# A routed-expert kernel: the tile loops written out, and every second tile loaded by a transposing DMA

### What does this kernel compute?

```python
x = x + tanh(g_xattn[0]) * xattn(layernorm(x), ctx, Wq, bq, Wk, bk)
# ffn(layernorm(x)), H = 512, I = 352, E = 8, TOPK = 2:
shared  = (sigmoid(flat @ shared_gate.T) * (flat @ shared_up.T)) @ shared_down.T
weights = softmax(flat @ router_w.T)
top_w, top_idx = top_k(weights, 2)          # comb: top_w put back at top_idx
ge = einsum('nh,eih->nei', bf16(flat), bf16(w_gate))
ue = einsum('nh,eih->nei', bf16(flat), bf16(w_up))
de = einsum('nei,ehi->neh', sigmoid(ge) * ue, bf16(w_down))
routed = (comb[:, :, None] * de).sum(axis=1)
x = x + tanh(g_ffn[0]) * (flat + shared + routed)
```

### What does the change do?

Six things change. The loops over tiles on all five engines that take part are written out, so that tile numbers are constants; TensorE reads the expert word of the next four tiles one step ahead. GpSimd's copy of the destinations into a second buffer, and a small addition beside it, go. Odd tiles are loaded by `dma_start_transpose` straight into xTt, already transposed, and their destination and weight by a second, small load into xm; TensorE has no `rows_in` for them and VectorE no copy. Even tiles stay as they were, with one buffer xTb in place of two. Rows of xg grow from 258 to 264 words, and GpSimd clears the added words. SyncE waits, before its first tile, also for the shared expert's down products of the first three batches, whose memory xTt uses.

```diff
-    ROW = N // 2 + 2
+    ROW = N // 2 + 8
...
             def load_tile(u, slot_, free):
                 if free is not None:
                     sp.wait_ge(s["xev"], free)
-                row = sp.value_load(erow[0:1, bass.ds(u, 1)], min_val=0, max_val=E * REG)
-                sp.dma_start(xt[:, slot_, :], xg[bass.ds(row, P), :]).then_inc(s_xl[slot_], 16)
+                row = sp.value_load(erow[0:1, u:u + 1], min_val=0, max_val=E * REG)
+                if slot_ % 2 == 0:
+                    sp.dma_start(xt[:, slot_ // 2, :], xg[bass.ds(row, P), :]).then_inc(s_xl[slot_], 16)
+                    return
+                if free is not None:
+                    sp.wait_ge(s["cgu"], free)
+                sp.dma_start_transpose(xTt[:, slot_ // 2], xg_rows[bass.ds(row, P), 0:N]).then_inc(s_xl[slot_], 16)
+                sp.dma_start(xm[:, slot_ // 2, :], xg[bass.ds(row, P), DST:DST + META]).then_inc(s_ml[slot_ // 2], 16)
...
-            with sp.Fori(1, QN) as q:
-                for r in range(SLOTS):
-                    load_tile(SLOTS * q + r, r, SLOTS * q + r - SLOTS + 1)
-            for u in range(SLOTS * QN, NE):
+            for u in range(SLOTS, NE):
                 load_tile(u, u % SLOTS, u - SLOTS + 1)
...
-                nc.gpsimd.tensor_copy(desti[:, r:r + 1], dest[:, bass.ds(u, 1)]).then_inc(s["didx"], 1)
-                pool.wait_ge(s["didx"], u + 1)
-                nc.gpsimd.tensor_tensor(carrier[:], half[:], half[:], ALU.add)
...
-            def wide(u, v, e):
+            def wide(u, r, q, e):
...
-                pe.wait_ge(s["xev"], u + 1)
+                v = r % 2
+                rows = xTt[:, r // 2] if v else xTb
+                if v:
+                    pe.wait_ge(s_xl[r], 16 * (q + 1))
+                else:
+                    pe.wait_ge(s["xev"], u + 1)
...
-                if not known or u + 1 < NE:
+                if r % 2 and (u + 1 < NE):
                     rows_in(u + 1, (r + 1) % SLOTS, q + 1 if r == SLOTS - 1 else q)
...
-            with pe.Fori(2, QN) as q:
-                ids = experts(q)
-                for r in range(SLOTS):
-                    step(q, r, ids)
...
+            ids = experts(0)
+            for u in range(NE + 3):
+                q, r = divmod(u, SLOTS)
+                if r == SLOTS - 1 and u + 1 < NE + 3:
+                    coming = experts(q + 1)
+                step(q, r, ids)
+                if r == SLOTS - 1:
+                    ids = coming
...
-            def rows_out(u, r):
-                dve.wait_ge(s["cxt"], u + 1)
+            def rows_out(u, r, q):
+                if r % 2:
+                    dve.wait_ge(s_ml[r // 2], 16 * (q + 1))
+                    V.tensor_tensor(dest[:, u:u + 1], xm[:, r // 2, 0:1], again[:, u:u + 1], ALU.max)
+                    V.tensor_copy(wt[:, u:u + 1], xm[:, r // 2, 1:2]).then_inc(s["xev"], 1)
+                    return
+                dve.wait_ge(s["cxt"], HALF * q + r // 2 + 1)
...
```

More of the change, by code:

```diff
@@ L37, in at_least @@
 def at_least(eng, sem, n):
-    if not isinstance(n, int) or n > 0:
+    if n > 0:
         eng.wait_ge(sem, n)
@@ L53, in gated_block @@
     TOK = TT * P
-    ROW = N // 2 + 2
+    ROW = N // 2 + 8
     DST, WT = N // 2, N // 2 + 1
+    META = 2
     GU = 2 * I + E
@@ L59, in gated_block @@
     SLOTS = 4
-    QN = NE // SLOTS
     NQ = (NE + 2) // SLOTS + 1
@@ L69, in gated_block @@
     xg = nc.dram_tensor("xg", (E * REG + P, ROW), U32, kind="Internal").ap()
+    xg_rows = xg.bitcast(BF16)
     z = nc.dram_tensor("z", (TOP * TOK + NE * P, N), BF16, kind="Internal").ap()
@@ L125, in gated_block @@
         slot = sb("slot", [P, TOP, LT], U32)
-        carrier = sb("carrier", [P, LT])
         cnt = sb("cnt", [P, E])
@@ L140, in gated_block @@
         wt = sb("wt", [P, NE], U32)
-        desti = sb("desti", [P, SLOTS], U32)
         lnb = [sb(f"lnb{c}", [P, LT, ROW], U32) for c in range(TOP)]
@@ L191, in gated_block @@
         assert zb_end <= w_end
-        (xt, xTb, hrow), x_end = place((
-            ("xt", [P, SLOTS, ROW], U32), ("xTb", [P, 2, NT, P], BF16), ("hrow", [P, 2, IT * P], BF16)), held)
+        HALF = SLOTS // 2
+        (xt, xm, hrow, xTb), x_end = place((
+            ("xt", [P, HALF, ROW], U32), ("xm", [P, HALF, META], U32), ("hrow", [P, 2, IT * P], BF16),
+            ("xTb", [P, NT, P], BF16)), held)
+        (xTt,), xTt_end = place((("xTt", [P, HALF, NT, P], BF16),), top + LT * last_b * N * 2)
+        assert xTt_end <= za_end
         assert x_end <= _end
@@ L202, in gated_block @@
             ("big", [P, max(NE, TT), E], F32), ("big2", [P, NE, E], F32), ("limit", [P, NE], F32), ("over", [P, NE], F32)),
-            held + SLOTS * ROW * 4)
+            held + HALF * (ROW + META) * 4)
         assert big_end <= _end
-        xtb = xt[:].rearrange("p s r -> p (s r)").bitcast(BF16).rearrange("p (s r) -> p s r", s=SLOTS)
+        xtb = xt[:].rearrange("p s r -> p (s r)").bitcast(BF16).rearrange("p (s r) -> p s r", s=HALF)
         lnb_rows = [v[:].rearrange("p j r -> p (j r)").bitcast(BF16).rearrange("p (j r) -> p j r", j=LT)[:, :, 0:N] for v in lnb]
@@ L215, in gated_block @@
             "xmm x1 base lgcopy lgT lgshift rexp pick order weight rank place placed scat rowsb rowsb2 sgate sup sigd hid hhi hlo dm shared "
-            "sent packed xT_in padrows padout tabs cxt xev cgu csig ch ct cev cy yev dchain pchain hot didx zsum comb outd").split()}
+            "sent packed xT_in padrows padout tabs cxt xev cgu csig ch ct cev cy yev dchain pchain rowpads hot zsum comb outd").split()}
         s_xl = [sem(f"xt_in{i}") for i in range(SLOTS)]
+        s_ml = [sem(f"xm_in{i}") for i in range(HALF)]
         s_yd = [sem(f"y_out{i}") for i in range(SLOTS)]
@@ L290, in _ @@
             sp.wait_ge(s["t2"], TT)
+            sp.wait_ge(s["dm"], LT * last_b)
             def load_tile(u, slot_, free):
@@ L364, in _ @@
             nc.gpsimd.memset(padr[:], 0).then_inc(s["padrows"], 1)
+            for c in range(TOP):
+                nc.gpsimd.memset(lnb[c][:, :, WT + 1:ROW], 0).then_inc(s["rowpads"], 1)
             chain = [0]
@@ L426, in scatter @@
             def scatter(b, c):
+                if b == 0 and c == 0:
+                    pool.wait_ge(s["rowpads"], TOP)
                 pool.wait_ge(s["order"], TOP * (b + 1))
@@ L479, in _, with send @@
             scatter(last_b, 1)
-            def send(u, r, q):
+            def send(u, r):
                 pool.wait_ge(s["yev"], u + 1)
[L483 to L489, removed]
-                nc.gpsimd.tensor_copy(desti[:, r:r + 1], dest[:, bass.ds(u, 1)]).then_inc(s["didx"], 1)
-                pool.wait_ge(s["didx"], u + 1)
-                nc.gpsimd.tensor_tensor(carrier[:], half[:], half[:], ALU.add)
                 nc.gpsimd.indirect_dma_start(
-                    out=z, out_offset=bass.IndirectOffsetOnAxis(ap=desti[:, r:r + 1], axis=0),
+                    out=z, out_offset=bass.IndirectOffsetOnAxis(ap=dest[:, u:u + 1], axis=0),
                     in_=ysb[:, r, :], in_offset=None).then_inc(s_yd[r], 16)
-            for r in range(SLOTS):
[L499 to L504, removed]
+            for u in range(NE):
+                send(u, u % SLOTS)
         @block.tensor
@@ L753, in experts @@
             def experts(q):
-                w = pe.value_load(epack_i[0:1, bass.ds(q, 1)], min_val=0, max_val=E ** (2 * SLOTS - 1) - 1)
+                w = pe.value_load(epack_i[0:1, q:q + 1], min_val=0, max_val=E ** (2 * SLOTS - 1) - 1)
                 return [(w // E ** i) % E for i in range(2 * SLOTS - 1)]
@@ L759, in rows_in @@
                 pe.wait_ge(s_xl[r], 16 * (q + 1))
-                at_least(pe, s["xev"], u)
+                at_least(pe, s["xev"], u - 1)
                 for k in range(NT):
-                    mm = pe.transpose(bankXT[:, k * P:(k + 1) * P], xtb[:, r, k * P:(k + 1) * P], identb[:])
+                    mm = pe.transpose(bankXT[:, k * P:(k + 1) * P], xtb[:, r // 2, k * P:(k + 1) * P], identb[:])
                 mm.then_inc(s["cxt"], 1)
-            def wide(u, v, e):
-                if isinstance(u, int) and u == 1:
+            def wide(u, r, q, e):
+                if u == 1:
                     pe.wait_ge(s["hid"], IT * NB)
-                pe.wait_ge(s["xev"], u + 1)
+                v = r % 2
[4 more added lines that the diff above has]
+                    pe.wait_ge(s["xev"], u + 1)
                 at_least(pe, s["ch"], u - 1)
@@ L771, in wide @@
                     for k in range(NT):
-                        mm = pe.matmul(bank[2 * v + half_][:, 0:I], xTb[:, v, k, :], wgu(k, bass.ds(e, 1), half_ * I, I),
+                        mm = pe.matmul(bank[2 * v + half_][:, 0:I], rows[:, k, :], wgu(k, bass.ds(e, 1), half_ * I, I),
                                        start=(k == 0), stop=(k == NT - 1))
@@ L783, in narrow @@
             def narrow(u, v, e):
-                if isinstance(u, int) and u == 0:
+                if u == 0:
```

(51 more changed lines are left out.)

### What does the profiler show before the change?

One profiled execution on the slowest core, in us unless ns is written; L12 is line 12 of the kernel. 1 busy time (PEld: TensorE's weight loads), 2 busy tenths in 40 slices (PEclk: granted clock), 3 DMA queues, 4 the chain that ended last, 5 costly groups with the idle time before them and its releaser, 6 DMA issues.

```text
span 318.6 us, 6145 instructions
## 1 busy us (share of the span) xinstructions
PE 295.3 (93%) x1595; PEld 208.9 (66%) x1608; DVE 212.9 (67%) x580; ACT 132.7 (42%) x236; POOL 156.2 (49%) x235
## 2 busy tenths in 40 slices
PE   8588779999999999999999999899999999999990
PEld 3346567787777767777887787666566666665730
DVE  0659778568764548776874787577677677676093
ACT  2346358822566842642823732243333433433000
POOL 3804996284930383194178173055565655566200
PEclk9979979999999999999999999999999999999997
DMA  7999499411152011002983992333434333339498
GB/s 240 353 228 287 95 209 215 182 69 66 66 164 103 0 68 66 0 2 31 210 190 87 205 205 70 100 101 105 130 99 119 112 99 107 124 86 317 149 379 323
DMA packets 30484, 45.90 MB, mean 144 GB/s; under 512 B 2880, under 2 KB 20032, under 8 KB 30464
## 3 DMA queue, kind: packets, MB, share of 16 engines
q1 hardware_dynamic: 19888, 27.66, 28.8%
q0 software_dynamic: 10432, 17.99, 24.1%
q10 hardware_dynamic: 144, 0.00, 0.0%
HBM read 39.58 MB, written 14.72 MB: 170 GB/s over the span
## 4 chain that ended last, share of the span: by engine, by line
PE 72%; issue 9%; DVE 7%; POOL 6%; ACT 2%; DMA 2%; DVEq 0%; SPq 0%; POOLq 0%; ACTq 0%
PE bank L772 15%; PE bank L515 12%; PE bank L516 11%; PE bank L517 11%; PE bank L789 8%; POOL xg L434 5%; PE bank L510 4%; PE bank L527 4%; PE bank L762 3%; PE bank L780 2%; PE bank L650 1%; DMA xg<-lnb,slot 1%; DVE acc L1474 1%; POOL hT_lo L423 1%; DVE prob L1109 1%
## 5 line engine op out<-in xcount | busy, mean ns | idle before, releaser
L1045 ACT ACTIVATE sigc<-bank 128x352 f32<-128x352 f32 x39 | 18.1, 464 | 55.0 <-PE bank L772 55.0
L494 POOL DMA_INDIRECT z<-ysb,desti x36 | 36.5, 1013 | 8.6 <-issue 8.3
L434 POOL DMA_INDIRECT xg<-lnb,slot x32 | 31.7, 991 | 9.9 <-issue 7.3
L772 PE MATMUL bank<-wgu_lo,xTb 128*128 x156 | 36.0, 313 | 0.0
L772 PE MATMUL bank<-wgu_hi,xTb 128*128 x156 | 36.0, 313 | 0.0
L1438 DVE TENSOR_TENSOR hrow<-sigc,bank 128x352 bf16<-128x352 f32 x39 | 20.3, 521 | 23.0 <-ACT sigc L1045 22.2
L1444 DVE TENSOR_SCALAR ysb<-bank,wt 128x512 bf16<-128x512 f32 x39 | 29.2, 748 | 3.6 <-PE bank L789 2.7
L515 PE MATMUL bank<-lnT_hi,sgu_lo 128*128 128x512 f32 (+2 forms) x72 | 29.6, 411 | 1.7 <-DVE lnT_lo L1146 1.7
L789 PE MATMUL bank<-wd_sb,hTb 128*128 (+1 forms) x106 | 29.4, 380 | 0.7 <-issue 0.2
L517 PE MATMUL bank<-lnT_hi,sgu_hi 128*128 128x512 f32 (+2 forms) x72 | 28.4, 394 | 0.0
L516 PE MATMUL bank<-lnT_lo,sgu_hi 128*128 128x512 f32 (+2 forms) x72 | 28.4, 394 | 0.0
(11 more groups left out here) (190 smaller groups left out, 687.4 us busy)
## 6 DMA issues: line engine op xcount, KB each, us to landing
xt<-xg SPq DMA_DIRECT2D x39, 129.0 KB
xT_raw<-xT SPq DMA_DIRECT2D x4, 1024.0 KB, 7.2
acc<-x SPq DMA_DIRECT2D x4, 1024.0 KB, 9.4
out<-acc SPq DMA_DIRECT2D x16, 256.0 KB, 4.0
wgu_lo<-wguT POOLq DMA_DIRECT2D x2, 1408.0 KB, 13.5
wgu_hi<-wguT POOLq DMA_DIRECT2D x2, 1408.0 KB, 13.8
cx<-ctxT SPq DMA_DIRECT2D x4, 512.0 KB, 3.7
wd_sb<-wdT POOLq DMA_DIRECT2D x2, 1024.0 KB, 10.8
```

The source lines that it names most:

```text
L434: nc.gpsimd.indirect_dma_start(out=xg, out_offset=bass.IndirectOffsetOnAxis(ap=slot[:, c, j:j + 1], axis=0), in_=lnb[c][:, j, :], in_offse ...
L494: nc.gpsimd.indirect_dma_start(out=z, out_offset=bass.IndirectOffsetOnAxis(ap=desti[:, r:r + 1], axis=0), in_=ysb[:, r, :], in_offset=None ...
L772: mm = pe.matmul(bank[2 * v + half_][:, 0:I], xTb[:, v, k, :], wgu(k, bass.ds(e, 1), half_ * I, I), start=(k == 0), stop=(k == NT - 1))
L1045: act.activation(sigc[:, v, :], bank[2 * v][:, 0:I], ACT.Sigmoid).then_inc(s["csig"], 1)
```

### What were the times without the change?

| | before |
|---|---|
| median of 3 runs (lowest to highest) | 319.14 us (317.94 to 322.13) |
| profiled execution, its own time | 320.33 us |
| its span in the profile | 318.6 us |
| PE (TensorE) busy | 295.3 us, 93% of the span |
| DVE (VectorE) busy | 212.9 us, 67% |
| POOL (GpSimd) busy | 156.2 us, 49% |
| ACT (ScalarE) busy | 132.7 us, 42% |
| DMA | 45.90 MB, mean 144 GB/s |

### What did the forecast say?

The prediction took TensorE to bound the kernel where the change acts. From 319.1 us it took 3.1 us for the written-out loops and 4.2 us for the lost transposes, giving 311.8 us, range 308 to 327.

### Faster or slower?

| | before | after |
|---|---|---|
| median of 13 runs each (lowest to highest) | 319.14 us (317.53 to 322.13) | 315.99 us (313.75 to 317.77) |
| profiled execution, its own time / span | 320.33 / 318.6 us | 316.65 / 314.8 us |
| last scatter into xg landed (end of its piece in the chain) | 197.09 us | 198.68 us |
| from there to the gate and up products of tile 8 | 22.58 us | 22.60 us |
| from there to the gate and up products of tile 38 | 92.94 us | 87.92 us |

What follows compares the result with a forecast made beforehand.

Steps and rivals of the forecast that it cites:

- the price of a written-out head of a group: Start of a group of four tiles, written out, expert word still to be read: 2.34 us, against 2.78 us at a new loop round.
- That TensorE bounds the tiles: In the tile loop the chain of waits runs through TensorE's matmuls from tile to tile, hardly anything between, 2.23 us apart.
- The worth of the written-out loops: In the tile loop seven rounds lose their branch: 7 x (2.78 - 2.34) = 3.1 us, all on the path.
- The transposes: Nineteen odd tiles lose four transposes that hold TensorE 0.22 us: 19 x 0.22 = 4.2 us, on the path.
- What lies behind the tiles: After the last tile's products: the sum 319.1 - 3.1 - 4.2 us has no term for this stage.
- The way to a slower kernel: Transposing loads don't keep up: 5.2 us each, 19 pairs cost 1.5 us more each, about 340 us; slower by over 2%: 0.22.

### Why the prediction had the direction and twice the size

The forecast was 311.8 us from 319.1 us: 3.1 us for seven loop rounds that lose their branch and 4.2 us for nineteen odd tiles that lose their transposes. Measured were 315.99 us, a gain of 3.6 us (2.7 to 4.5). The main cause: the tiles gave 5.2 us and not 7.3 us (93.05 to 87.87 us from the last scatter's landing to the gate and up products of the last tile), and the stage behind them gave some of that back, about 1 us over all kernels with transposing loads. Three steps of the sum failed, by about 1 us each: the price of a written-out head of a group, the worth of the transposes at the first five tiles, and the stage behind the tiles, which it took as fixed. The range of 308 to 327 us held the result, but an outcome within 2% had been given 0.28 and a gain of over 2% 0.50.

- **That TensorE bounds the tiles: right.** It is busy 93% of the span before and after, and the odd tiles came 0.22 us faster each in the steady part, as forecast: four tiles took 8.94 us with plain loads and 8.51 us with every second one transposed, both with the expert word's read out of the way, and (8.94 - 8.51) / 2 = 0.22.
- **The worth of the written-out loops: mis-sized.** Forecast were 7 x (2.78 - 2.34) = 3.1 us; with the loops alone written out the tiles took 91.05 us in place of 93.05 us, 2.0 us. The step that failed is the 2.34 us for a written-out group head. It was read off one place, tile 4, right at the start; why that one is shorter was not tried. From tile 11 on a written-out head took 2.40 to 2.53 us with the loops alone written out (2.44 us in the mean) and 2.27 to 2.58 us after the whole change (2.47 us), since the read of the next expert word, which stayed in the code, stops TensorE for some 0.2 us. The row for it stood in the same chain of the kernel before, from tile 35 to the written-out tile 36, 2.44 us (283.35 to 285.79):

```profile
283.35 1.19 PE bank L772 x8
...
285.79 1.19 PE bank L772 x8
```

By that row the loops are worth 7 x (2.78 - 2.44) = 2.4 us. Of that 0.2 us went at the start, where tile 8's products came after 22.8 us with the loops written out and after 22.6 us before. With the read moved behind the down products the head vanished (2.24 us throughout) and the loops were worth 3.7 us.
- **The transposes: right for 14 of 19 tiles.** They gave 3.2 us of 4.2 us. The 14 in the steady part paid in full, 14 x 0.22 = 3.1 us; the first five paid 0.2 us in place of 1.1 us. There SyncE issues its loads one after the other and a transposing load holds it 1.2 to 1.3 us, a plain one 0.35 us, so that the first tiles come later. With tiles 0 and 2 asked for by ScalarE, 0.3 us came back; with that and the moved read tile 8's products came 0.5 us earlier than with the moved read alone (21.78 against 22.29 us). So SyncE's issuing is shown for a third to a half of the 0.9 us missing there; the rest stays open.
- **What lies behind the tiles: left out.** The sum took it as fixed. In seven profiles with transposing loads and the early load of z it took 28.2 to 30.1 us, mean 29.4; in five without, 28.1 to 28.9, mean 28.4. The two profiles of the kernel after itself have 28.2 and 29.75 us, so the size for it alone is uncertain. Of the 1 us, 0.6 us pass before the second half of z is asked for and 0.4 us behind that. The second half of z can only be asked for when the last tiles' scatters have landed, and these run in the DMA engines with the load of the first half. With that load put off, VectorE no longer waited for a scatter, but the time rose to 320.15 us; and the kernel before has such waits too. That the collision causes the 1 us is not shown, and its cause stays open.
- **The balance.** 5.2 us less 1 us is 4.2 us, inside the measured 2.7 to 4.5 us. The stage ahead of the tiles is not in it: with the same granted clock in its first 50 us it ended at nearly the same time before and after (0.90: 198.83 and 198.68 us; 0.93: 197.09 and 196.64 us). Nor are the wide rows: alone they measured 1.0015 (0.9981 to 1.0049).
- **The way to a slower kernel: not taken.** It supposed a transposing load of 5.2 us; it took 2.8 us from issue to landing, against 2.2 us for the plain load of a tile. The Trainium skill, page "Advanced Engine Details and Errata", section "X-Bar Transpose (TRN2)", says that such transfers are as fast as regular ones. By landing the trace nearly agrees, but not by issue, 1.23 us against 0.34 us on SyncE (medians).
- **Branches.** A loop head cost 0.34 us more than a written-out one (2.78 against 2.44 us). The Trainium skill, same page, section "Control Flow Timing", gives about 0.1 us for a compare and branch. The trace shows three times that per round, but a round also counts on and forms the place of the expert word in a register, and no run here takes these apart.

### What carries over to other kernels?

Where an engine is never idle, price each instruction of its sequencer that is left in the loop and not only the one that is taken out; read the price from the full pipeline and in more than one place. Try a register's read in another place: here it cost some 0.2 us behind the gate and up products and nothing behind the down products. When a stage gets shorter, look at who issues its first transfers and at what the stage behind it shares with its end.

### What did the runs show of the hardware that was not expected?

- A transposing load of 128 x 512 bf16 held SyncE 1.23 us per issue (median; 1.21 to 2.03 us over all kernels), a plain load of the same tile 0.34 us, while the landing differed by 0.6 us only (2.8 against 2.2 us).
- Moving one register read by six matmuls took four tiles from 8.72 to 8.51 us.
- After TensorE had stood for 3.7 us, the granted clock was 0.50 from 200 to 205 us, and a tile's gate and up products took 2.19 us in place of 1.19 us.
- Ahead of the tiles the granted clock differs between executions of one program, and the landing of the last scatter goes with it: 192.74 us with a mean clock of 1.00 in the first 50 us, 198.68 to 199.75 us with 0.90 or 0.91.
- Nine writes of zero rows to HBM, issued by SyncE between 11 and 18 us, landed 10.4 to 11.5 us after their issue (medians of four profiles) with rows of 1,032 bytes, 129 KB each, and after 7.3 to 7.9 us (nine profiles) with rows of 1,056 bytes, 132 KB each. In the run that widened and cleared the rows and changed nothing else it was 7.9 us. In the kernel's time it didn't show (ratio 1.0015).
